# Making the stationary one-hots of the count matmuls contiguous in a graph-network kernel

### Which function is being tuned?

```python
agg = jax.ops.segment_sum(x[src], dst, num_segments=N)
h = jax.nn.relu(agg @ W_rel + b_rel + x @ W_root)
```

### Which lines change?

`oh_a` is laid out as T rows of 128 adjacent elements per buffer, no longer with the T columns interleaved. Each row is written by a comparison of its own of a new 128-wide iota with one element of `a_tab` per partition. `oh_k` stays interleaved and is made as before, by one comparison.

```diff
-        oh_a = m.sbuf("oh_a", [P, RING, P * WPI * HALVES], F16)
+        oh_a = m.sbuf("oh_a", [P, RING, WPI * HALVES, P], F16)
+        iota_row = m.sbuf("iota_row", [P, P], F16)
...
+            g_.iota(iota_row[:, :], pattern=[[1, P]], base=0, channel_multiplier=0,
+                    allow_small_or_imprecise_dtypes=True)
...
-                a = oh_a[:, r, 0:P * T].rearrange("p (a t) -> p a t", t=T)
                 k = oh_k[:, r, 0:KEYS * T].rearrange("p (k t) -> p k t", t=T)
                 for u in range(tiles):
                     for h in range(HALVES):
                         ins = t_.matmul(ps_cnt[r % 2][:, u * KEYS:(u + 1) * KEYS],
-                                        a[:, :, u * HALVES + h], k[:, :, u * HALVES + h],
+                                        oh_a[:, r, u * HALVES + h, :], k[:, :, u * HALVES + h],
                                         start=(h == 0), stop=(h == HALVES - 1))
...
                 dve.wait_ge(cnt_ready, n + 1)
-                at = bass.ds(WPI * HALVES * ROUNDS * g + it * T, T)
-                for to, tab, w in ((oh_a, a_tab, P), (oh_k, k_tab, KEYS)):
-                    ins = v_.tensor_tensor(
-                        to[:, r, 0:w * T].rearrange("p (a t) -> p a t", t=T),
-                        iota_rep[:, 0:w, 0:T],
-                        tab[:, at].unsqueeze(1).broadcast_to([P, w, T]), ALU.is_equal)
-                ins.then_inc(oh_ready, 1)
+                first = WPI * HALVES * ROUNDS * g + it * T
+                for t in range(T):
+                    v_.tensor_scalar(oh_a[:, r, t, :], iota_row[:, :],
+                                     a_tab[:, bass.ds(first + t, 1)], None, ALU.is_equal)
+                v_.tensor_tensor(
+                    oh_k[:, r, 0:KEYS * T].rearrange("p (k t) -> p k t", t=T),
+                    iota_rep[:, 0:KEYS, 0:T],
+                    k_tab[:, bass.ds(first, T)].unsqueeze(1).broadcast_to([P, KEYS, T]),
+                    ALU.is_equal).then_inc(oh_ready, 1)
```

### What did one profiled run look like?

One profiled execution on the slowest core, in us unless ns is written; L12 is line 12 of the kernel. 1 busy time (PEld: TensorE's weight loads), 2 busy tenths in 40 slices (PEclk: granted clock), 3 DMA queues, 4 the chain that ended last, 5 costly groups with the idle time before them and its releaser, 6 DMA issues. The chain is left out here.

```text
span 1428.2 us, 28647 instructions
## 1 busy us (share of the span) xinstructions
PE 1088.4 (76%) x8805; PEld 1026.7 (72%) x8806; DVE 772.0 (54%) x2080; ACT 568.8 (40%) x1413; POOL 332.8 (23%) x280
## 2 busy tenths in 40 slices
PE   0002679999899899799989999716967878778693
PEld 0001569899799799799879988716967868778693
DVE  1979654665565456455456554235455554545542
ACT  0504325335244253343434433224635446455462
POOL 2464100030110101101101011113244342433421
PEclk9995789999899899999999999757989889898897
DMA  7420110010100101101001010055445336153324
GB/s 208 149 68 0 45 45 1 23 37 2 39 11 27 39 1 38 39 1 38 10 30 37 2 30 23 19 170 140 98 91 151 90 87 158 30 151 90 87 45 112
DMA packets 67290, 87.94 MB, mean 62 GB/s; under 512 B 8992, under 2 KB 58450, under 8 KB 66839
## 3 DMA queue, kind: packets, MB, share of 16 engines
q1 hardware_dynamic: 41074, 54.88, 12.6%
q0 software_dynamic: 26112, 31.71, 10.7%
HBM read 63.87 MB, written 26.67 MB: 63 GB/s over the span
## 5 line engine op out<-in xcount | busy, mean ns | idle before, releaser
L1892 DVE TENSOR_TENSOR gTl<-g,gTh 128x256 fp32r<-128x256 f32 x224 | 160.5, 721 | 170.1 <-ACT gTh L1754 162.9
L835 PE MATMUL bank<-oh_k,oh_a 128*128 128x125 f16 x1250 | 190.6, 290 | 63.1 <-DVE oh_k L1191 43.9
L196 PE MATMUL bank<-hTh,w_ihh 128*128 128x250 f32 (+1 forms) x624 | 190.4, 305 | 4.8 <-DVE hTl L1427 4.7
L713 ACT ACTIVATE counts<-bank 128x250 f16<-128x250 f32 (+3 forms) x325 | 122.0, 377 | 167.3 <-PE bank L835 164.4
L1191 DVE TENSOR_TENSOR oh_a<-iota_rep,a_tab 128x512 f16<-128x512 f16 (+1 forms) x325 | 142.5, 439 | 74.4 <-PE bank L835 57.2
L196 PE MATMUL bank<-w2h,gTh 128*128 128x256 f32 x448 | 133.3, 297 | 64.7 <-DVE gTl L1892 64.7
L835 PEld LDWEIGHTS bank<-oh_k,oh_a 128*128 128x128 f16 x1250 | 115.9, 119 | 90.8 <-DVE oh_k L1191 40.5
L647 POOL DMA_INDIRECT rows_d<-rows,posu x50 | 65.3, 1305 | 485.8 <-DVE posu L1405 428.8
L197 PE MATMUL bank<-hTl,w_ihh 128*128 128x250 f32 (+1 forms) x624 | 175.7, 282 | 0.0
L198 PE MATMUL bank<-hTh,w_ihl 128*128 128x250 f32 (+1 forms) x624 | 175.3, 281 | 0.0
L844 PE MATMUL bank<-counts,xn 128*128 128x250 f16 (+2 forms) x1300 | 173.0, 279 | 3.0 <-issue 2.7
(11 more groups left out here) (234 smaller groups left out, 2347.2 us busy)
## 6 DMA issues: line engine op xcount, KB each, us to landing
raw_e<-in_L_ffn_W SPq DMA_DIRECT2D x32, 512.0 KB, 6.8
x_blk<-rows_d SPq DMA_DIRECT2D x29, 260.0 KB, 2.8
w1h<-in_L_ffn_W POOLq DMA_DIRECT2D x7, 1024.0 KB, 6.4
w2h<-in_L_ffn_W POOLq DMA_DIRECT2D x7, 1024.0 KB, 9.3
out<-acc_d SPq DMA_DIRECT2D x1, 3125.0 KB, 12.0
raw<-in_L_gnn_W_ih SPq DMA_DIRECT2D x6, 512.0 KB, 3.6
xn_row<-xn_d SPq DMA_DIRECT2D x12, 250.0 KB
x_row<-in_x SPq DMA_DIRECT2D x12, 250.0 KB
```

The costliest lines, as they stand in the source:

```text
L196: nc.tensor.matmul(out, lh, rh, start=start, stop=False)
L713: a_.activation(to, of, ACT.Copy).then_inc(cnt_taken, 1)
L835: ins = t_.matmul(ps_cnt[r % 2][:, u * KEYS:(u + 1) * KEYS], a[:, :, u * HALVES + h], k[:, :, u * HALVES + h], start=(h == 0), stop=(h == ...
L1892: v_.tensor_tensor(gT[1][:, m, :], g32[:, m % 2, :], gT[0][:, m, :], ALU.subtract).then_inc(gl_ready, 1)
```

### What were the times without the change?

| what | value |
|---|---|
| time, median of 3 runs | 1425.69 us (1423.18 to 1429.51) |
| span of the profiled execution | 1428.2 us |
| TensorE matmuls busy | 1088.4 us (76%) |
| VectorE busy | 772.0 us (54%) |
| count matmuls (line 835) | 1250, 190.6 us, 290 ns each |
| comparisons for `oh_a` (line 1191) | 325, 142.5 us, 439 ns each |
| comparisons for `oh_k` (line 1191) | 325, 142.2 us, 438 ns each |
| one stage, from the next one's start | about 58 us |
| starts of one round's two comparisons in a full stage | 0.33 us apart |
| a per-partition scalar operation of VectorE, 125x1280 fp32 (line 1180) | 0.87 us |
| register instructions of VectorE for line 1191's addresses | 290 of about 60 ns and 290 of 40 ns |

### What was predicted before the run?

It took TensorE to set the pace in the stages and VectorE in the prologue. From 1425.7 us: -2 for the count matmuls, +4 for exposed VectorE time in the stages, +2 for the prologue, about 1430 us, range 1400 to 1448.

### What happened to the run time?

Change in run time: +2.5%.

The change made the kernel slower: 1462.74 us (1459.43 to 1466.43) against 1425.06 us for the kernel before, a ratio of 1.0252 with a 95% interval of 1.0225 to 1.0279. The profiled execution spans 1460.3 us, where the one of before spans 1428.2 us.

A forecast was written before the change was run, and what follows sets the result against it.

The forecast's parts named there:

- the likeliest case named: Whole kernel: time within 0.5% of before, chance 0.41; slower by over 0.5% had 0.33, faster by over 0.5% 0.26.
- The failing step is the price of a small comparison: VectorE's one-hot rounds: 0.10 to 0.13 us per 128-wide comparison, 0.40 to 0.52 for four, a round 0.73-0.85 us.
- The mechanism at the subtraction: Aggregate's low part: 13 slower rounds ahead add 0.8 to 2.3 us; 0 to 0.9 us exposed per stage, +4 us.
- TensorE's small gain: Count matmuls: interleaved moving operand keeps 0.117 us spacing; at most 18 ns saved in 325 rounds, 6 us, mostly hidden: -2 us.
- the sign that I read it from: Count matmuls' weight load: grows only from 98 to 116 ns when both operands are interleaved, 18 ns against 57 ns of spacing.
- The prologue's mechanism: Prologue on VectorE: each comparison waits out a GpSimd instruction; five per round instead of two leave three rounds behind, +2 us.

### Why was the prediction wrong?

The main cause of the slowdown is VectorE's time for four small comparisons in place of one wide one: 0.65 us against 0.33, so a round of one-hots takes 0.98 us instead of 0.67. Thirteen rounds a stage stand on VectorE ahead of the subtraction that TensorE needs for its next matmuls, and TensorE came to wait 1.2 to 2.5 us for it in eleven of the thirteen stages, 21.3 us in all, where it had not waited. With that subtraction alone moved ahead of the last three of these rounds, the kernel took 1435.7 us in place of 1462.7, and the wait was gone. With the four small comparisons writing the interleaved layout of before, so with no contiguous operand at all, the kernel took 1489.3 us.

- **The forecast was 1430 us, within 1400 to 1448. The time was 1462.7 us.** The direction of the point was right, the size was not, and the likeliest case named was no difference.
- **The failing step is the price of a small comparison.** I had estimated 0.10 to 0.13 us for a comparison of 128 elements, from the wide comparison of before, which has two tensors in and no scalar: 0.54 ns an element and 0.33 us from start to start. It measured 0.163 us. One scalar comparison of 512 elements took 0.27 us, so about 0.13 us of the 128-wide one doesn't depend on its width, and some 0.27 ns an element does. The elements cost less than estimated; the fixed part, which is paid four times, was missed. The Trainium skill, "VectorE: DVE Perf Modes", section "The perf-mode tier table", gives scalar operations on bf16 a mode four times and two-tensor ones a mode twice the base rate; the fp16 ones here agree, with 0.27 ns an element against the 0.54 of the wide comparison. The Trainium skill, on the same page, section "The TRN2 errata", says that an operation reading SBUF pays a fixed extra latency per instruction and asks for tiles of 512 elements or more; these runs agree, with 0.13 us of the 0.163.
- **The mechanism at the subtraction was right, and its term was mis-sized for that reason.** I had forecast that 0 to 0.9 us of VectorE's added time would be exposed per stage, 4 us in all; TensorE's wait for the subtraction measured 21.3 us. In the stage looked at, the subtraction had waited 0.23 us for ScalarE and was done 1.18 us before TensorE needed it. Thirteen rounds at 0.313 us more are 4.07 us; less those 1.41 us, 2.66 us are left, and the trace shows a wait of 2.50. The sum doesn't hold for every stage: six show 2.0 to 2.5 us, the four in which TensorE itself is held up at the start 1.3 to 1.5, one with half the columns 1.2, and two none.
- **TensorE's busy time was in no term.** For the same 5716 matmuls ahead of the experts it grew from 683.7 to 691.3 us. 5.3 us of it lie in three stages in which the granted clock fell to the lower level (1.2 GHz) for some 3.3 us about when TensorE's wait for the subtraction ended. With the subtraction moved ahead the busy time was 684.2 us, so these 7 us came back with the 21.3 us of the wait.
- **TensorE's waits for `oh_k` were in no term either.** They grew from 19.9 to 28.6 us, and with the subtraction moved ahead they stayed at 29.2 us; the part ahead of the experts was then 9.6 us longer than before, about as much as these waits had grown. They lie almost all at the start of every second stage, where VectorE itself stands idle, before as after, and waits for nothing that the profile shows. In one such stage it stood 6.4 us ahead of its first instruction in place of 4.9. How much of the growth comes from this standstill and how much from the slower rounds behind it, and why the standstill is longer, stays open.
- **TensorE's small gain was right.** I said that the interleaved moving operand, not the weights, sets the spacing of 0.117 us, and put the gain at 2 us. With only the weights read contiguously the kernel took 1424.2 us against 1428.0, a ratio of 0.998. With only the moving operand read contiguously the spacing fell to 0.067 us and the kernel took 1407.8 us. But the sign that I read it from was wrong in part: I had laid 18 ns in the weight load to the stride of the weights. The load stayed at 115 ns with contiguous weights and fell to 98 ns only when both operands were contiguous.
- **The prologue's mechanism was right, and its size is not settled.** Each small comparison there waits out a GpSimd instruction of about 2.4 us, and I put the loss at 2 us. The first stage begins 1.4 us later; with the subtraction moved ahead, which leaves the prologue as it was, it began 4.4 us later. So one trace gives this term to no better than 3 us.

### What carries over to other kernels?

Before an instruction is split, price the parts at their own width and form: here 128 elements took 0.163 us from start to start and 512 took 0.27, so four parts cost 2.4 times the whole. Before an operand is laid out anew, find out which operand the matmul waits for: reading the weights contiguously gave 0.2%, reading the moving operand so gave 1.5% even with one more block of work in the experts. And on an engine that is half idle, add up the time ahead of each result that the busy engine waits for; its slack of 1.4 us in the stage looked at decided this case, not its busy share of 54%.

### What did the runs show of the hardware?

- A moving operand of 125 fp16 elements at a step of four elements kept the matmuls at 0.11 to 0.117 us; adjacent, 0.067 us, and 0.06 us with the weights adjacent too. The Trainium skill, "SBUF — State Buffer", in the note on cachelines under "Door 1: The DMA port swizzle", allows a step of 8 bf16 elements free of charge. For TensorE's moving operand a step of four 16-bit elements was not free here, and the measurement decides.
- The stride of the moving operand shows in the records of the weight loads: their median was 115 ns with interleaved moving and contiguous weights, 113 ns the other way round, and 98 ns with both contiguous.
- A scalar comparison that writes every fourth fp16 element took about 0.2 us from start to start, against 0.163 us with adjacent elements.
- Five address calculations a round in place of one did not lengthen a round: rounds with constant addresses at the start of the prologue and rounds in the loops both took 0.98 us. Whether they have a part in VectorE's longer standstill at the start of every second stage was not tested.
- At the lower granted clock (0.50 in the row, 1.2 GHz) matmuls with 250 fp32 columns started 0.21 us apart, at the higher one 0.117 us. It fell in three of the eleven stages in which TensorE had stood idle for the subtraction; before such a fall it had stood idle 2.0 to 2.5 us.
